# A recommendation tower on eight cores: the one-hot lookup stage without GpSimd's zero additions, its tables in sixteen loads, and a new order of work

## What was changed

Five things change. The rests stay only from the eighth duo on; the gathers of the sixth and seventh duo wait instead until DVE has built 19 and 49 one-hot matrices. The semaphore updates of the lookup, one per six builds before, are one per build and one per matmul step, and DVE may build 36 ahead instead of 30. The small tables are read from their own tensors, each in two loads (112 and 13 partitions), 16 in all, instead of in 4 loads of an array laid on the host with 128 partitions. `MOVED` and the planner's other constants are new, so all orders of work are planned anew. By `MOVED` the units become 57 F, 38 R and 5 I, still 100; the score columns of the R units fill three chunks of the first layer instead of four.

```diff
-MOVED = (0, 3, 4, 6, 12)
+MOVED = (0, 2, 2, 6, 9)
...
-SIX = 6
-SIX_END = [min(e, b + SIX) for b0, e in zip([0] + HOT_END, HOT_END) for b in range(b0, e, SIX)]
+HOT_LOADS = [slice(0, 112), slice(112, 125)]
...
-REST, OPEN = 1, 2
-T_REST, EASE = 1.65, 8
-REST_COLS = (512, 256)
-T_LAND, T_FIRST_ROWS = 1.4, 19.0
+OPEN = 2
+T_RESTS, EASE = {0: 1.65}, 8
+REST_COLS = {0: (512, 256)}
+HOLDS = {HOT + 1: (19, 9.65), HOT + 2: (49, 16.3)}
+T_LAND, T_FIRST_ROWS = 2.1, 17.0
...
+def rests_before(n, part):
+
+    return n > max(HOLDS) and part in REST_COLS
...
-POOL_WAIT, ROWS_LEAD = 2.0, 4
-LEAD, LEAST, CHAIN = 2, 3, 1
-STALL, GAP, SOON = 0.02, 0.2, 0.1
-FLUSH, MLP_GAP, MLP_PACE = 6, 2, 4
-AHEAD, BEHIND, BACK = 4, 8, 6
+POOL_WAIT, ROWS_LEAD = 0.5, 2
+LEAD, LEAST, CHAIN = 4, 3, 2
+STALL, GAP, SOON = 0.05, 0.4, 0.5
+FLUSH, MLP_GAP, MLP_PACE = 2, 2, 1
+AHEAD, BEHIND, BACK = 2, 8, 6
...
-A_MOST, P_MOST, V_MOST = 3, 2, 1
+A_MOST, P_MOST, V_MOST = 2, 2, 1
...
-                if REST and part == 0 and paced(v) and self.pool[-1][0] == "gather":
-                    self.pool.append(("rest", v, 0))
-                    gather_at = max(gather_at, self.pool_t + T_REST)
+                if part == 0 and v in HOLDS:
+                    self.pool.append(("hold", v, 0))
+                    gather_at = max(gather_at, HOLDS[v][1])
+                elif rests_before(v, part) and self.pool[-1][0] == "gather":
+                    self.pool.append(("rest", v, part))
+                    gather_at = max(gather_at, self.pool_t + T_RESTS[part])
...
-            def load_tables(n):
-                cols = slice(HOT_AT[2 * n], HOT_AT[2 * n + 2])
-                sp.dma_start(tables_sb[:, cols], hot_tables[:, cols]).then_inc(hot_in[n], 16)
+            def load_table(h):
+                f, at = HOT_FIELDS[h], HOT_AT[h]
+                table = tables[f].rearrange("(p r) d -> p (r d)", p=HOT_PARTS)
+                for parts in HOT_LOADS:
+                    sp.dma_start(tables_sb[parts, at:at + DIM * HOT_SPLIT[h]], table[parts, :]).then_inc(hot_in[h], 16)
...
+            def hold(n):
+
+                pool.wait_ge(hot_built, HOLDS[n][0])
...
-                        if c == 0 and h % 2 == 0:
-                            pe.wait_ge(hot_in[n], 16)
-                        if i == 0 or SIX_OF[i] != SIX_OF[i - 1]:
-                            pe.wait_ge(hot_built, SIX_OF[i] + 1)
+                        if c == 0:
+                            pe.wait_ge(hot_in[h], 16 * len(HOT_LOADS))
+                        pe.wait_ge(hot_built, i + 1)
...
-                        if i + 1 in SIX_END:
-                            op.then_inc(turned if i + 1 == HOT_END[n] else hot_used, 1)
+                        op.then_inc(turned if i + 1 == HOT_END[n] else hot_used, 1)
...
-                op = nc.vector.tensor_scalar(hot[:, i % HOT_SLOTS, :], hot_ids[:, h, :], float(c), None, ALU.is_equal)
-                if i + 1 in SIX_END:
-                    op.then_inc(hot_built, 1)
+                nc.vector.tensor_scalar(hot[:, i % HOT_SLOTS, :], hot_ids[:, h, :], float(c), None,
+                                        ALU.is_equal).then_inc(hot_built, 1)
...
-                    while built < min(HOT_END[u] + HOT_SLOTS - SIX, len(HOT_STEPS)):
+                    while built < min(HOT_END[u] + HOT_SLOTS, len(HOT_STEPS)):
```

More of the change, by code:

```diff
@@ L64 @@
 HOT_SLOTS = 4 * FPROD_SLOTS
-SIX = 6
-SIX_END = [min(e, b + SIX) for b0, e in zip([0] + HOT_END, HOT_END) for b in range(b0, e, SIX)]
-SIX_OF = {i: g for g, end in enumerate(SIX_END) for i in range(SIX_END[g - 1] if g else 0, end)}
+HOT_LOADS = [slice(0, 112), slice(112, 125)]
 Z_TILES = 64
@@ L179, in lay_moving @@
     return out.reshape(NC, P, 8 * DIM)
[L182 to L187, removed]
 def lay_inner(w):
@@ L721, with dlrm_tower @@
 assert EARLY[:HOT] == [("duo", n) for n in range(HOT)]
+RESTS = [(v, part) for what, v, part in POOL if what == "rest"]
+RESTED = [sum(len(REST_COLS[part]) for _, part in RESTS[:i]) for i in range(len(RESTS))]
 HALVED = {u: i for i, u in enumerate(u for what, u, _ in POOL if what == "half")}
-def dlrm_tower(nc, dense_t, ids, first_ids, tables, hot_tables, mlp_w, w_standing, w_moving, w_inner, out):
+def dlrm_tower(nc, dense_t, ids, first_ids, tables, mlp_w, w_standing, w_moving, w_inner, out):
     unit_banks = [("u", 2 * (u % U_SLOTS) + half) for u in range(len(ALL) - U_SLOTS, len(ALL)) for half in range(2)]
@@ L756, in dlrm_tower @@
         mlp_sb = sb("mlp_sb", [P, W1_COLS + W2_COLS + M1 + M2 + M2])
-        tables_sb = sb("tables_sb", [P, HOT_AT[-1]])
+        tables_sb = sb("tables_sb", [HOT_PARTS, HOT_AT[-1]])
         hot_ids = sb("hot_ids", [HOT_PARTS, 2 * HOT, BLOCK])
@@ L784, in dlrm_tower @@
         wi_in = sem("wi_in")
-        hot_in = [sem(f"hot_in{n}") for n in range(HOT)]
+        hot_in = [sem(f"hot_in{h}") for h in range(2 * HOT)]
         ids_row_in = sem("ids_row_in")
@@ L859, in load_moving @@
                 sp.dma_start(wr_ring[:, c % WR_SLOTS, :], w_moving[c]).then_inc(wr_in[c % WR_SLOTS], 16)
-            def load_tables(n):
-                cols = slice(HOT_AT[2 * n], HOT_AT[2 * n + 2])
-                sp.dma_start(tables_sb[:, cols], hot_tables[:, cols]).then_inc(hot_in[n], 16)
-            for n in range(2):
-                load_tables(n)
+            def load_table(h):
[3 more added lines that the diff above has]
+                    sp.dma_start(tables_sb[parts, at:at + DIM * HOT_SPLIT[h]], table[parts, :]).then_inc(hot_in[h], 16)
+            for h in range(4):
+                load_table(h)
             for c in range(2):
                 load_standing(c)
-            for n in range(2, HOT):
-                load_tables(n)
+            for h in range(4, 2 * HOT):
+                load_table(h)
             for c in range(2, WF_SLOTS):
@@ L939, in halve, with rest @@
                                         ALU.add).then_inc(halved, 1)
-            def rest(i):
-                for j, cols in enumerate(REST_COLS):
-                    if i == 0 and j == 0:
+            def rest(i, part):
+                for j, cols in enumerate(REST_COLS[part]):
+                    before = RESTED[i] + j
+                    if before == 0:
                         pool.wait_ge(ids_spread, 2)
@@ L947, in rest @@
                     else:
-                        pool.wait_ge(rested, len(REST_COLS) * i + j)
+                        pool.wait_ge(rested, before)
                     zeros = warm_up[:, 0:cols]
                     nc.gpsimd.tensor_tensor(zeros, zeros, zeros, ALU.add).then_inc(rested, 1)
-            rests = [a for what, a, _ in POOL if what == "rest"]
+            def hold(n):
+                pool.wait_ge(hot_built, HOLDS[n][0])
             pool.wait_ge(ids_in, 16)
@@ L960, in _ @@
                 elif what == "rest":
-                    rest(rests.index(a))
+                    rest(RESTS.index((a, part)), part)
+                elif what == "hold":
+                    hold(a)
                 elif what == "half":
@@ L992, in duo @@
                         h, c = HOT_STEPS[i]
-                        if c == 0 and h % 2 == 0:
-                            pe.wait_ge(hot_in[n], 16)
-                        if i == 0 or SIX_OF[i] != SIX_OF[i - 1]:
-                            pe.wait_ge(hot_built, SIX_OF[i] + 1)
+                        if c == 0:
+                            pe.wait_ge(hot_in[h], 16 * len(HOT_LOADS))
+                        pe.wait_ge(hot_built, i + 1)
                         at = HOT_AT[h] + DIM * c
-                        op = pe.matmul(bank[h % 2 * DIM:(h % 2 + 1) * DIM, 0:BLOCK], tables_sb[0:HOT_PARTS, at:at + DIM],
+                        op = pe.matmul(bank[h % 2 * DIM:(h % 2 + 1) * DIM, 0:BLOCK], tables_sb[:, at:at + DIM],
                                        hot[:, i % HOT_SLOTS, :], start=(c == 0), stop=(c == HOT_SPLIT[h] - 1))
-                        if i + 1 in SIX_END:
-                            op.then_inc(turned if i + 1 == HOT_END[n] else hot_used, 1)
+                        op.then_inc(turned if i + 1 == HOT_END[n] else hot_used, 1)
                     if n + 2 < HOT:
@@ L1223, in build @@
                 if i >= HOT_SLOTS:
[L1225 to L1228, removed]
-                    else:
-                        dve.wait_ge(hot_used, six + 1 - sum(end < last for end in HOT_END))
-                op = nc.vector.tensor_scalar(hot[:, i % HOT_SLOTS, :], hot_ids[:, h, :], float(c), None, ALU.is_equal)
-                if i + 1 in SIX_END:
-                    op.then_inc(hot_built, 1)
+                    old = i - HOT_SLOTS
+                    if old + 1 in HOT_END:
+                        dve.wait_ge(turned, TURN_AT["duo", HOT_END.index(old + 1)] + 1)
+                    else:
+                        dve.wait_ge(hot_used, old + 1 - sum(end <= old for end in HOT_END))
+                nc.vector.tensor_scalar(hot[:, i % HOT_SLOTS, :], hot_ids[:, h, :], float(c), None,
```

(8 more changed lines are left out.)

## The program it belongs to

```python
e = jnp.stack([tbl_f[ids[:, f]] for f in range(40)], axis=1)   # (2048, 40, 64), tables of 1000 to 125000 rows
i_idx, j_idx = np.triu_indices(40, k=1)                        # 780 pairs of fields
viW = jnp.einsum('bpd,pde->bpe', e[:, i_idx], W)               # W: (780, 64, 64), one matrix per pair
z = jnp.einsum('bpe,bpe->bp', viW, e[:, j_idx])                # 780 scores per sample
h = jnp.concatenate([z, dense_ctx], axis=1)                    # (2048, 796)
h = jnp.maximum(h @ W_top1 + b_top1, 0.0)                      # 512
h = jnp.maximum(h @ W_top2 + b_top2, 0.0)                      # 256
y = h @ W_top3                                                 # (2048, 1)
```

## The kernel as it stood

| What | Value |
|---|---|
| Measured times | 198.04 us (median), 196.88, 213.64 |
| The profiled execution's own time | 196.58 us |
| Span of cores 0 to 3 | 181.2, 181.2, 181.2, 181.8 us |
| Span of cores 4 to 7 | 194.1, 194.1, 192.7, 194.4 us |
| PE busy on the profile's page (span 194.1 us) | 175.3 us, 90% |
| DVE busy | 150.0 us, 77% |
| ACT busy | 130.5 us, 67% |
| POOL busy | 128.0 us, 66% |
| POOL zero additions, 30 of them | 25.4 us |
| One-hot builds, 68 of them | 20.4 us |

### Profiler output for the unedited kernel

How to read it: one execution, slowest core, us unless ns; L and a number is a source line. 1 busy time by engine, 2 the same in 40 slices (tenths; PEclk the granted TensorE clock), 3 DMA queues, 4 the chain that set the end, 5 groups by cost and what they waited for, 6 DMA issues and landing times.

```text
span 194.1 us, 3809 instructions; the slowest of 8 cores (181.2 to 194.4 us)
## 1 busy us (share of the span) xinstructions
PE 175.3 (90%) x1104; PEld 94.8 (49%) x1104; DVE 150.0 (77%) x192; ACT 130.5 (67%) x949; POOL 128.0 (66%) x175
## 2 busy tenths in 40 slices
PE   6498979897988879899999499999999999999895
PEld 3265645541634523536525255554346545366672
DVE  3988957358979578979799498999999999946200
ACT  7204003146984029988859696989999999999042
POOL 3888878888887888788878300661989477496000
PEclk9879999999999999999999979999999999999999
DMA  4994105953185453566855133353203210000000
GB/s 57 277 299 163 30 14 152 279 137 97 49 189 129 130 168 93 151 174 167 193 142 162 24 109 109 111 164 93 68 11 104 58 50 5 0 0 0 3 0 2
DMA packets 11320, 20.17 MB, mean 104 GB/s; under 512 B 2194, under 2 KB 2339, under 8 KB 11299
## 3 DMA queue, kind: packets, MB, share of 16 engines
q1 hardware_dynamic: 9250, 17.83, 32.3%
q0 software_dynamic: 2048, 2.10, 6.4%
q10 hardware_dynamic: 2, 0.00, 0.0%
HBM read 19.93 MB, written 0.00 MB: 103 GB/s over the span
## 4 chain that ended last, share of the span: by engine, by line
PE 74%; issue 9%; DVE 8%; DMA 3%; ACT 3%; another core or an unknown queue 1%; SPq 0%; DVEq 0%
PE u_ps L1046 22%; PE u_ps L1051 21%; PE z_ps L1080 11%; PE turn_ps L1101 6%; PE z_ps L998 5%; DMA tables_sb<-in_hot_tables 3%; PE u_ps L1042 2%; DVE rprod_A L1275 2%; PE turn_ps L1009 2%; DVE fprod L1249 2%; PE u_ps L1157 2%; DVE fprod L1231 2%; PE u_ps L1101 1%; DVE rprod_V L1275 1%
## 5 line engine op out<-in xcount | busy, mean ns | idle before, releaser
L1350 ACT ACTIVATE rprod_A<-rprod_A 128x64 f32<-128x64 f32 x448 | 107.4, 245 | 11.2 <-issue 6.9
L1350 ACT ACTIVATION_READ_ACCUMULATOR rprod_A<-rprod_A 128x1 f32 x448 | 85.6, 191 | 0.5 <-issue 0.5
L910 POOL DMA_INDIRECT rows<-in_tbl,ids_all x64 | 61.6, 963 | 19.0 <-issue 14.9
L1249 DVE TENSOR_TENSOR fprod<-u_ps,x 128x1024 f32<-128x1024 f32 x45 | 53.6, 1218 | 11.8 <-PE u_ps L1051 6.4
L924 POOL TENSOR_TENSOR rprod_P<-rprod_P 128x512 f32<-128x512 f32 (+4 forms) x60 | 36.4, 607 | 28.0 <-DVE rprod_P L1275 24.3
L1046 PE MATMUL u_ps<-wr_ring,x 64*128 64x512 f32 x200 | 50.9, 617 | 2.3 <-DVE rprod_A L1275 2.0
L1051 PE MATMUL u_ps<-x,wf_ring 64*128 64x256 f32 x360 | 48.2, 396 | 4.0 <-DVE rprod_A L1270 2.8
L1051 PEld LDWEIGHTS u_ps<-x,wf_ring 64*128 64x128 f32 x360 | 33.7, 190 | 20.3 <-issue 13.6
L1275 DVE TENSOR_TENSOR rprod_A<-u_ps,rows 128x1024 f32<-128x1024 f32 x26 | 30.9, 1218 | 4.4 <-PE u_ps L1046 4.2
L1046 PEld LDWEIGHTS u_ps<-wr_ring,x 64*128 64x128 f32 x200 | 17.7, 188 | 23.2 <-issue 13.8
L1080 PE MATMUL z_ps<-fprod,ones 128*32 128x512 f32 x180 | 25.3, 602 | 2.6 <-issue 1.9
(11 more groups left out here) (65 smaller groups left out, 99.2 us busy)
## 6 DMA issues: line engine op xcount, KB each, us to landing
wr_ring<-in_w_moving SPq DMA_DIRECT2D x25, 256.0 KB
wf_ring<-in_w_standing SPq DMA_DIRECT2D x23, 256.0 KB
mlp_sb<-in_mlp SPq DMA_DIRECT2D x9, 256.5 KB
tables_sb<-in_hot_tables SPq DMA_DIRECT2D x2, 576.0 KB
tables_sb<-in_hot_tables SPq DMA_DIRECT2D x2, 512.0 KB, 6.6
rows<-in_tbl,ids_all POOLq DMA_INDIRECT x64
wi_sb<-in_w_inner SPq DMA_DIRECT2D x1, 320.0 KB
mlp_sb<-in_mlp SPq DMA_DIRECT2D x1, 255.5 KB
```

The costliest lines, as they stand in the source:

```text
L910: nc.gpsimd.indirect_dma_start(rows[:, n, s, par * DIM:(par + 1) * DIM], None, tables[f], bass.IndirectOffsetOnAxis(ap=ids_all[:, s, f:f + ...
L1249: nc.vector.tensor_tensor(fprod[:, f % FPROD_SLOTS].rearrange("p h (g b) -> p h g b", g=TWIN), u_ps[:, bank:bank + 2, :].rearrange("p h (g ...
L1350: op = nc.scalar.activation(of[:, j, :], of[:, j, :], ACT.Copy, accum_out=sum_at(u, j))
```

## Timing with the edit

Change in run time: -1.1%.

The kernel before took 196.88, 197.29, 198.04 and 213.64 us (median 197.66), the changed kernel 194.93, 195.06, 208.81 and 208.95 us. The slow ones among these runs (213.64 us, and the two near 209 us, in which cores had a granted clock of 0.85) and all runs slow in this way further down, save those of the last experiment, are left out of what is compared. The ratio of the others is 0.9894, 95% interval 0.9847 to 0.9941: about 2.1 us faster, 1.1%, at 195.0 us.

The account below looks back on a forecast made before the run. DVE's one-hot builds were taken to bound the lookup and PE to set the end behind it. The terms -5.1 + 3.7 - 2.0 = -3.4 us on 198.04 gave 194.6 us, range 190.5 to 199 in 8 of 10.

Parts of the forecast that it names:

- within 2%: Whole kernel: the outcome that the time ends within 2% of the kernel before, given a chance of 0.45.
- The lookup: Lookup, 5 to 27 us, bound by DVE's one-hot builds: about 5 us off the path every core walks.
- the zeros: Lookup: three rests that fall into DVE's builds go, so 11 builds no longer cost 6.0 us instead of 2.4; -3.6 us.
- the updates by six: Lookup: with an update per step PE runs about one record behind the last build, no longer twelve; -1.5 us.
- The order of work: PE behind the lookup: twelve R units become F, +6.0 us of sums; one first-layer chunk less; net +3.7 us.
- The waits for DVE: PE behind the lookup: DVE, POOL and ScalarE lose twelve sums over features, so PE's waits for DVE shrink; -2.0 us.
- The way to be wrong that was named: Late die, cores 4 to 7: late weight loads turn the front's gain into waits, PE's added sums stay; ends at 201 us.

Follow-up runs that it names:

- the last experiment: The changed kernel without any of POOL's zero additions, gathers keeping their wait for the duo two before; all runs took 238 to 242 us.

## Looking back

### Why the forecast came near although all three of its terms missed

**What the prediction said.** 5.1 us off the lookup, 3.7 us added on PE by twelve units moved from one kind to the other, 2.0 us of waits for DVE taken back: 194.6 us, range 190.5 to 199, with "within 2%" the likeliest. Measured: 2.1 us less (ratio 0.9894, interval 0.9847 to 0.9941), that is within 2%, faster, and inside the range. That it came near is in good part luck: 3.0 to 3.8 us instead of 5.1 for the lookup, 1.4 us off instead of 3.7 on for the order, nothing instead of 2.0 for the waits, and a hold on the slowest core that the sum didn't have, nearly cancel. The sum also set out from 198.04 us, where the ratio sets out from 197.1.

**The main cause of the small outcome.** The kernel got faster because the lookup hands over to PE 3 to 4 us earlier and the new order shortens what follows by 1.5 us. Only 2.1 us of that arrive, because the slowest core sits on a die (the trailing die, some 12 us behind the other in the kernel before) whose engines are held up while GpSimd issues its gathers, the indirect DMAs that fetch the table rows. The change is worth 3.9 us where the last twelve duos' gathers are replaced by plain loads (188.06 to 184.2 us, the latter from two runs), and 4.5 to 5.7 us on three cores of the other, quick die once a late gather there is mended (181.2 to between 175.5 and 176.7 us), but 2.1 us in the kernel as it is. In the profiles the trailing die's median core gained 4.6 us (194.1 to 189.5), its slowest, which is the metric, only 1.1 (194.4 to 193.3).

Three runs point at the gathers. Plain loads in their place brought the trailing die from 192 to 194 us to 184.5, level with the other; leaving out the later weight loads left it at 192.1; and packing the gathers closer, without the zeros between them, held PE for 40.5 us in one wait and the kernel for 238 to 242 us. The trace of the changed kernel shows such a hold on core 1, POOL at its fourth gather of a group and at the zeros behind it:

```profile
52.10 0.44 PE L1017 MATMUL turn_ps<-ident,rows 128*128 128x128 f32 x2
52.47 1.14 PE L1059 MATMUL u_ps<-x,wf_ring 64*128 64x256 f32 x8
53.01 0.94 POOL L914 DMA_INDIRECT rows<-in_tbl,ids_all  x1 [0.27 <-issue]
53.96 1.75 POOL L955 TENSOR_TENSOR warm_up<-warm_up 128x512 f32<-128x512 f32 x2
55.27 0.69 DVE L1276 TENSOR_TENSOR rprod_A<-u_ps,rows 128x512 f32<-128x512 f32 x1 [2.98 <-remote]
55.31 0.37 ACT L1343 COPY x<-turn_ps 128x256 f32<-128x256 f32 x1 [3.77 <-remote]
```

PE's transposes are over by 52.54 us, yet ScalarE's copy, which waits for them, starts at 55.31, and DVE at 55.27. In the semaphore events of this core PE's counts of two finished units arrive at 55.25 and 55.38 us, 0.13 us apart, though a unit takes 0.86 us: the work was done, the news of it came late and in a bunch. On the four cores of this die counts less than 0.3 us apart occur 40 times, each time 0.9 to 1.7 us after the last of a group of four gathers; on the other die never. With plain loads in place of the later gathers there are none after 32 us on any core. A low clock is no cause: PE stood idle at a granted clock of 1.00 from 54.0 to 55.3 us, and only then did the clock fall, to a mean of 0.58 up to 57 us. In the run without zeros it was 1.00 (2.4 GHz) before PE stopped and 0.50 (1.2 GHz) during the stop.

**The lookup (said: 3.6 us for the zeros, 1.5 us for the updates by six).** The mechanism was right, the size too large. The first unit moved from 27.4 to 24.4 us on the slowest core and from 27.3 to 23.5 on a quick one, 3.0 and 3.8 us in place of 5.1; the median of all eight cores moved by 3.8 us. With the zeros alone put back into the changed kernel it starts 2.1 and 2.9 us later, which is their share; the rest, 0.9 us, is that of loads and updates together. The missed step: once the builds (VectorE's one-hot comparisons) are quick, PE bounds the lookup itself, from the first table's landing at 7.2 us on, without a gap. The saving was counted on DVE and could not exceed what PE left: on the quick core the last build ended 5.1 us earlier than before (25.4 to 20.3 us), but PE needed until 23.5 us for its steps.

**The order of work (said: +3.7 us on PE).** Wrong in sign. The new order with the old lookup is faster, ratio 0.9927 (0.9882 to 0.9972), 1.4 us. The step that failed is the price of twelve added sums at the mean of the present ones, 0.5 us each. PE sums two units side by side, and a unit without a partner takes as long as two, about 1.0 us. In the kernel before 5 of the 45 units that PE sums had no partner, in the new order 1 of 57 on the quick die. So PE's sums grew by 2.9 us on a quick core (25.3 to 28.2) instead of 6.0. The units themselves, taken as equal in price, fell from 95.9 to 93.5 us, and the layer's missing chunk gave its 1.7 us; from the first unit to the end the quick core took 152.4 us instead of 153.9. For the units, fewer changes from one kind of matmul to another (47 stretches instead of 56) would explain the fall, as the first unit behind another kind shows 1.06 us in the chain and a following one 0.86; no run isolated it.

**The waits for DVE (said: 2 us come back).** The wait before the sums did fall, 3.3 to 0.8 us on the slowest core. But PE found new ones there, 4.0 us for DVE's products and 4.0 us for ScalarE's copies, of which the hold shown above is one. On the quick die PE waited for DVE hardly at all in either kernel, so there was nothing to take back. The prediction also read that die's PE as busy without a gap from 38 to 160 us; it stood idle for 0.4 us there, which changes nothing.

**The way to be wrong that was named.** It blamed late weight loads for the trailing die. With the later weight loads left out that die still ended at 192.1 us. The die was rightly seen as the danger, for a wrong reason.

**What was not foreseen: a gather held by the builds.** On the quick die one gather takes 4.39 us instead of 0.94 and ends 0.8 us after the last build, and PE later waits 2.9 to 3.4 us for its rows; with a pause of 0.5 to 1.1 us put into the builds three of four cores fell from 180.2 to 181.0 us to between 175.5 and 176.7 us. The Trainium skill, "SBUF — State Buffer", section "SBUF: two separate sides", describes a "DVE blocks DMA" trap: in certain fast modes on SBUF data VectorE keeps GpSimd off a port pair they share, and GpSimd "cannot write the descriptors". The trace agrees in that a gather waits for VectorE, with 4.39 us behind unbroken builds against 0.94 us with a pause. It differs in the length: the page has the pair held for one instruction, while here the gather was held across some 17 builds of 0.2 us. And most gathers pass: the one before it took 1.06 us under the same builds, and with the zeros put back all eight under unbroken builds took 1.00 to 1.04 us on a quick core. Those held all came right behind a wait of GpSimd for the builds; what decides among these is open. This costs the quick die alone, so the kernel's time doesn't show it.

**What stays open.** Why one die holds back the engines' news of finished work while gathers are issued, and the other doesn't, no run here shows. Nor is it shown why the hold goes on for 8 us after the last gather in the run without zeros.

### What to carry to other kernels

Before pricing a change, look at every core: where one die trails by 5 to 7%, gains on the common path may not reach the slowest core, and the cause of its lag is the larger prize (here 8 to 9 us). Do not price added work at the mean of its kind when the order of work changes as well, and ask which engine will bound a stage after the present bound is gone. Ask also whether work that is added runs beside other work or alone. GpSimd gathers deserve their own look: here one behind a wait was held by unbroken VectorE work on SBUF, and gathers also had to be spaced.

### What the hardware showed unexpectedly

- GpSimd's additions of zeros stretch VectorE's one-hot builds from 0.22 to between 0.4 and 0.65 us each, but on the trailing die they are worth their price later: without them a kernel of 195 us takes 238 to 242.
- A gather instruction of 0.94 us took 4.39 us, and on one core each of two runs 6.83 us, when it came behind a wait of GpSimd for VectorE's builds and these ran without a pause; a pause of 0.19 to 0.55 us let it through. Gathers that did not follow such a wait took 1.00 to 1.07 us under the same builds.
- The sums of two units ran side by side on PE: a pair took 1.00 us, one unit alone 1.05.
- On one die of a chip PE stood still for 40.5 us, and VectorE and ScalarE longer, while GpSimd issued gathers without a break (DMA share 0.13 to 0.15) and for 8 us after the last of them; the other die, under the same gathers, ran at full pace (177.4 to 180.6 us).
- On that die PE's counts of finished work arrived in bunches, 0.9 to 1.7 us after each group of four gathers.
